# Adjacency tiles loaded in four column quarters, with one semaphore for each half

**Profile.** One profiled execution on the slowest core, in us unless ns is written; L12 is line 12 of the kernel. 1 busy time (PEld: TensorE's weight loads), 2 busy tenths in 40 slices (PEclk: granted clock), 3 DMA queues, 4 the chain that ended last, 5 costly groups with the idle time before them and its releaser, 6 DMA issues.

```text
span 287.7 us, 4416 instructions
## 1 busy us (share of the span) xinstructions
PE 201.5 (70%) x1142; PEld 160.7 (56%) x1150; DVE 170.0 (59%) x807; ACT 183.0 (64%) x316; POOL 163.3 (57%) x214
## 2 busy tenths in 40 slices
PE   1899999654862839968777696676969479366730
PEld 0688888433652628756656585564758247244620
DVE  4367556252354448657775863967578688545840
ACT  2148987996595097887977879697796122232510
POOL 7612121100177086878857776878768887888630
PEclk9999999989597868999999999999799958989995
DMA  7999999999999999999999999999622322222230
GB/s 179 349 431 437 415 439 424 419 436 433 426 420 424 419 411 413 407 410 412 406 417 416 412 393 401 407 382 419 229 60 68 92 68 76 80 74 69 73 112 6
DMA packets 23548, 88.96 MB, mean 309 GB/s; under 512 B 7334, under 2 KB 15967, under 8 KB 19424
## 3 DMA queue, kind: packets, MB, share of 16 engines
q1 hardware_dynamic: 13648, 75.76, 64.7%
q0 software_dynamic: 5760, 12.86, 12.9%
q10 hardware_dynamic: 4112, 0.02, 0.8%
HBM read 84.26 MB, written 8.42 MB: 322 GB/s over the span
## 4 chain that ended last, share of the span: by engine, by line
DMA 43%; PE 22%; issue 13%; POOL 9%; DVE 6%; ACT 3%; POOLq 1%; SPq 0%; DVEq 0%; ACTq 0%
DMA out<-yo 27%; PE out_ps L433 9%; DMA wh_rows<-Wh 7%; DMA G<-wh_rows,J 7%; PE pack_ps L452 4%; POOL G L391 4%; POOL yo L406 3%; PE a_ps L425 2%; DMA X<-in_x 2%; ACT mask L566 2%; POOL Oc L400 2%; PE info_bank L471 1%; PE out_ps L488 1%; DVE wsb L850 1%; PE a_ps L462 1%
## 5 line engine op out<-in xcount | busy, mean ns | idle before, releaser
L566 ACT ACTIVATE mask<-adjb,neg_half 128x2048 bf16<-128x2048 int32 x64 | 125.6, 1989 | 6.4 <-PE pack_ps L454 3.3
L391 POOL DMA_INDIRECT G<-wh_rows,J x96 | 100.8, 1050 | 41.2 <-issue 19.4
L452 PE MATMUL pack_ps<-mask,bit_w 128*128 128x256 bf16 x512 | 69.7, 295 | 44.3 <-ACT mask L566 34.6
L452 PEld LDWEIGHTS pack_ps<-mask,bit_w 128*128 128x128 bf16 x512 | 52.4, 105 | 47.6 <-ACT mask L566 37.5
L850 DVE CUSTOM_DVE_ANT_0 wsb<-G,Wh 128x256 f32<-128x256 f32 x64 | 26.8, 421 | 19.8 <-DMA G<-wh_rows,J 19.8
L881 DVE SCALAR_TENSOR_TENSOR u<-X,out_ps 128x256 f32<-128x256 f32 x32 | 15.4, 482 | 38.2 <-POOL yo L406 36.4
L433 PE MATMUL out_ps<-WT,xT 128*128 128x256 f32 x128 | 35.0, 399 | 0.1
L488 PE MATMUL out_ps<-G,dg 128*128 128x257 f32 x128 | 34.5, 393 | 0.0
L462 PE MATMUL a_ps<-Wh,R 128*128 128x256 f32 x64 | 22.2, 432 | 11.2 <-DVE dot L850 10.9
L400 POOL TENSOR_SCALAR Oc<-row_no,einf,we 128x128 f32<-128x128 f32 x32 | 26.3, 822 | 3.1 <-ACT we L603 1.9
L603 ACT ACTIVATE we<-sim 128x6 f32<-128x6 f32 x16 | 3.3, 208 | 38.9 <-DVE sim L871 38.9
(11 more groups left out here) (112 smaller groups left out, 283.1 us busy)
## 6 DMA issues: line engine op xcount, KB each, us to landing
adjb<-in_adj SPq DMA_DIRECT2D x32, 2048.0 KB, 14.6
wh_rows<-Wh POOLq DMA_DIRECT2D x8, 516.0 KB, 17.6
X<-in_x SPq DMA_DIRECT2D x4, 1024.0 KB, 10.4
out<-yo SPq DMA_DIRECT2D x32, 128.0 KB, 1.7
G<-wh_rows,J POOLq DMA_INDIRECT x96, 6.5
wsb<-in_L_gnn_W SPq DMA_DIRECT2D x1, 256.0 KB, 3.3
adj_d<-in_adj ACTq DMA_DIRECT2D x1, 16.0 KB, 11.8
```

Of the source, the lines that this page charges most:

```text
L391: pool.indirect_dma_start(out=G[:, g, c, :], out_offset=None, in_=wh_rows, in_offset=bass.IndirectOffsetOnAxis(ap=J[:, t, c:c + 1].bitcast ...
L452: pe.matmul(pack_ps[t % 2][:, 0:WORDS], bit_w[:, q, :], mask[:, t % 2, q * WORDS:q * WORDS + WORDS], start=q == 0, stop=False)
L566: part = act.activation(mask[:, t % 2, lo:lo + N // 2], adjb[:, t % NA, lo:lo + N // 2], ACT.Sign, bias=neg_half[:, 0:1])
```

**Timings so far.**

| | before |
|---|---|
| time, median of 3 runs | 289.5 us (289.23 to 289.62) |
| profiled execution: its time | 289.52 us |
| its span | 287.7 us |
| mean granted TensorE clock | 0.916 |
| busy TensorE / VectorE / ScalarE / GpSimd | 201.5 / 170.0 / 183.0 / 163.3 us |
| compare, 64 halves | 125.6 us, 1989 ns each |
| bytes moved by all transfers | 88.96 MB |
| one adjacency load on SyncE's queue (28 in the loop) | 328 ns to issue |

**Computes.**

```python
# x (4096, 256) f32, adj (4096, 4096) int32 with about two ones in a row, W (256, 256) f32
Wh = x @ W.T
norms = jnp.linalg.norm(Wh, axis=1, keepdims=True)
sim = Wh @ Wh.T / (norms * norms.T + 1e-8)
mask = (adj > 0) | jnp.eye(N, dtype=bool)
alpha = softmax(where(mask, sim, -inf), axis=1)
out = layernorm(x + alpha @ Wh)
```

**Patch.** Each adjacency tile is loaded by four transfers of 1024 columns. Quarters 0 and 1 count up one semaphore of the buffer, quarters 2 and 3 another; each half of the compare waits for its own. The order in which SyncE waits, loads and stores is the same, and so are the buffers.

```diff
+NQ = 4
-        adj_loaded = [sem(f"adj_loaded{i}") for i in range(NA)]
+        half_loaded = [[sem(f"half_loaded{i}_{h}") for h in range(2)] for i in range(NA)]
...
+            def load(t):
+
+                for c in range(NQ):
+                    lo = c * N // NQ
+                    sp.dma_start(adjb[:, t % NA, lo:lo + N // NQ],
+                                 adj_t[:, t, lo:lo + N // NQ]).then_inc(half_loaded[t % NA][2 * c // NQ], 16)
...
             for i in range(NA):
-                sp.dma_start(adjb[:, i, :], adj_t[:, i, :]).then_inc(adj_loaded[i], 16)
+                load(i)
             for s in range(SLOTS):
                 t = s + NA
                 if t < T:
                     wait(sp, cmp_done, t - NA + 1)
-                    sp.dma_start(adjb[:, t % NA, :], adj_t[:, t, :]).then_inc(adj_loaded[t % NA], 16)
+                    load(t)
...
             def compare(t, h):
 
                 lo = h * N // 2
+                wait(act, half_loaded[t % NA][h], 8 * NQ * (t // NA + 1))
                 if h == 0:
-                    wait(act, adj_loaded[t % NA], 16 * (t // NA) + 16)
                     wait(act, packed, t - 1)
```

**Outcome.** The edit cost 1.7% of the run time.

| | before | after |
|---|---|---|
| time, median of 4 | 289.44 us (289.23 to 289.62) | 294.44 us (293.38 to 294.65) |
| ratio | | 1.0166 (1.014 to 1.0192) |
| profiled execution: its time, span | 289.52, 287.7 us | 294.64, 292.8 us |

The kernel became 5.0 us slower (4.1 to 5.6 by the interval of the ratio, which is not taken from the two medians). The granted TensorE clock is not the cause: two executions of the kernel before took 289.06 us each at a mean granted clock of 0.871 and of 0.916, and two of the kernel after 294.64 and 294.65 us at 0.891 and 0.915.

A forecast was written before the change was run, and what follows sets the result against it. The prediction took the transfers to bound the kernel until about 205 us. Earlier release 0, further packets 2 to 3 us, drain unchanged: 289.5 + 2 = 291.5 us, range 287 to 297 in 8 cases of 10.

The forecast's parts named there:

- The transfers bound the kernel until about 205 us: Load phase: transfer engines over 90% busy from slice 2 to slice 28, idle after the last adjacency tile lands.
- the drain: After the loads: the remaining seventeen slots were predicted to stay as they were.
- The pace of some 6.1 us a tile: Steady part: two yo buffers give two tiles per output-store wait, the pace at which transfers move a tile's bytes.
- The earlier release of the first half: Compare's wait for adjacency: worth at most 2.9 us, counted 0 because the few waits lie early, with transfers at full rate.
- at most 9 ns a packet: Adjacency loads: price per further packet, from 47 against 38 ns per KB; 12288 packets over 16 engines, at most 7 us.
- the discount: Packet cost of at most 7 us taken as 2 to 3: slice 2 is partly start-up, longer packets may hide it.
- The strongest way to the other side: Other queue's gathers and Wh stores go sooner, landing-to-release 10 us shrinks by 3 at the end: 286.5 us; faster 0.27.

**Why the prediction was right in the cause and wrong in the size.**

**The cause.** The kernel is 5.0 us slower (294.44 against 289.44 us, ratio 1.0166, 1.014 to 1.0192) because each adjacency row of 16 KB now travels as four packets of 4 KB, in a phase in which the transfers set the pace. The decisive run kept one transfer and one wait for each tile and only cut the rows into 4 KB packets: 295.94 us against 289.15, 6.8 us slower. Two transfers of 8 KB packets cost 1.0 us, the four of 4 KB 5.0 us, eight of 2 KB 10.1 us. The last packet of the adjacency ends 5.7 us later (214.1 against 208.4 us).

**"The transfers bound the kernel until about 205 us, the drain stays": right.** The last half compare starts 5.6 us later (223.0 against 217.4 us), and what follows takes 69.8 us against 70.3. The pace of some 6.1 us a tile was read a little low from its rows: the stores at 133.68 and 160.41 us stand four tiles apart, 6.7 us each; the 28 issues of loads from 28.4 to 194.8 us give 6.2.

**"The earlier release of the first half is worth 0": right.** With the four quarters kept and all of them waited for before the first half, the kernel took 293.92 us, a ratio of 1.0154 (1.0134 to 1.0175), that of the change within its interval (1.014 to 1.0192). The waits for the adjacency did rise from 2.9 to 12.0 us, but, as an argument, a compare that starts earlier brings no byte earlier while the engines of the transfers are never idle.

**"An estimate of at most 9 ns a packet, at most 7 us, and since a longer packet may hide it I take 2 to 3 us": this step failed, in size; the measured term is 5.0 us.** The price came from the rate of X, loaded in rows of 1 KB (47 ns per KB on an engine), against that of adjacency rows of 16 KB (38 ns), and was good. In the records of single packets a row of 16 KB took 625.5 ns on average as one packet and 4 times 164.3, 657.2 ns, as four: 10.6 ns for each further packet, 8.3 ns by the medians (611 and 159 ns). Start-up was no reason for a discount either: from 7 to 14 us, where the rate of X was read, its packets of 1 KB took 46.5 ns each. What failed is the discount from 7 us to 2 or 3: what was to hide the price hid less than half. The queues of the page sum to 78.8% of 287.7 us before and 80.4% of 292.8 us after, 226.7 and 235.4 us, 8.7 us more (8.5 us in the records). From 8 to 200 us the durations of the packets sum to 1.013 of the time of 16 engines before and to 1.029 after; they overlapped more, by 1.6% of 192 us, 3.1 us. 8.5 - 3.1 = 5.4 us, against 5.0 measured. No row stood behind the discount. Without it the sum would have been 296.5 us, 2 us above the measured time; with it, it lay 3 us below. The range of 287 to 297 us was wide enough to hold the time.

The Trainium skill, on the page "DMA: Bandwidth & Descriptors", section "Why small descriptors are slow (HBM only)", names a fixed overhead of about 3 cycles for each packet inside the DMA engine; at the 850 MHz that the page gives for the fabric, an estimate of 3.5 ns, or 2.7 us for 12288 packets over 16 engines. The runs agree that there is a price for each packet, but the kernel paid 5.0 us, and the measurement decides.

**"The strongest way to the other side: the other queue takes its turns sooner and the slots follow the landings more closely, 286.5 us": the mechanism came, the gain did not.** The stores of Wh landed in 7.9 instead of 17.6 us and work on the first output tile began at 128.5 instead of 133.1 us. But a lead there moves no load to an earlier end: in both kernels the last half compare starts 9 us after the last packet of the adjacency (217.4 after 208.4 us before, 223.0 after 214.1 us after). Two transfers of 8 KB packets show it best: first output tile begun at 126.3 us, 6.8 us ahead, and the kernel 1.0 us slower. Each output store still takes 11 to 15 us in the queue behind the loads, with two output buffers, and this pace takes the lead back. That last link, store to pace, was read from the chain of waits; no run changed it.

The Trainium skill, on the page "DMA: Bandwidth & Descriptors", section "Queues, rings and completion order", says that an engine serves its queues in turn, a packet at a time. The landing of the stores of Wh goes the way of that: 17.6 us beside 16 KB packets, 17.3 us in the run that kept them for tiles 0 to 13, 8.6 us beside 8 KB and 7.9 us beside 4 KB. Turns alone do not give these sizes: by an estimate from the median durations a turn of one packet from each queue lasted 771, 469 and 319 ns (611, 309 or 159 ns and 160 ns of the other queue), and from the second to the third the landing hardly fell.

**What was not foreseen, and what the loss does not need:** SyncE's issues of the loads were held up (median 870 ns against 328) and the first output store went out 7.8 us after GpSimd began on its tile (0.6 us before). With quarters for tiles 0 to 13 alone the loads around that store were whole and the kernel was still 3.2 us slower; with quarters for tiles 14 to 31 alone it was 3.8 us slower. The loss lies in both parts of the span, about in proportion to their packets. That the late stores cost nothing at all is not shown.

**Open:** the kernel with one transfer for each tile is 1.5 us slower than the change with as many packets of 4 KB, and the two kernels with quarters in one part of the span together cost 7.0 us where the change costs 5.0. A part of the total, 1 to 2 us, depends on something other than the number of packets; in the first case packets that took 0.8 ns longer account for 0.8 us of it.

**What to carry to other kernels.**

Where the transfers are over 90% busy, cutting a transfer along its contiguous rows is not free: count the packets and price them, here the kernels lost 4 to 10 ns of an engine's time for each further one, with packets of 2 to 8 KB. The earlier release of a part of the tile paid nothing here, where the compare had waited 2.9 us in all for its loads; count such waits before you cut. A cut that keeps the rows whole was not tried. A lead that an intermediate stage gained ahead of a full queue was no gain at the end here: ask what the last load does.

**What the runs showed of the hardware that was not expected.**

The size of the packets in one queue sets how fast another queue is served: the stores of Wh (516 KB each) landed in 17.6 us beside 16 KB packets and in 8.6 us beside 8 KB, at a cost of 1.0 us; smaller packets gained little more (7.9 us at 4 KB, 7.6 us at 2 KB).

The duration of a packet in the queue of the loads is close to a straight line in its size: medians of 46, 84, 159, 309 and 611 ns for 1, 2, 4, 8 and 16 KB. An estimate from these: 9 ns for the packet and 37.6 ns for each KB.

What the kernel loses for a packet is not one number. Over 16 engines: two transfers of 8 KB packets 1.0 us for 4096 further packets of data, 4 ns each; the change 5.0 us for 12288, 6.5 ns; eight transfers of 2 KB packets 10.1 us for 28672, 5.6 ns. But one transfer with 4 KB packets 6.8 us for 12288, 8.9 ns; quarters for tiles 0 to 13 alone 3.2 us for 5376, 9.6 ns; for tiles 14 to 31 alone 3.8 us for 6912, 8.8 ns. By the intervals of the ratios the first three lie between 2.7 and 7.2 ns and the last three between 7.3 and 11.2; why is not known.

Where in the span the rate falls depends on more than the packets: from 29 to 58 us the changed kernel moved 391 GB/s and the one with a single transfer 415, with the same 4 KB packets, although the latter ended later. A 4 KB packet of the adjacency took 173 ns there on average in the first and 161 ns in the second; each is one profiled execution.
